# A recurrence over chunks of 16 tokens, behind a stage of projections: the data of its first two steps loaded during the projections' last tile

## What was changed

A pair of buffers (`Ahead`) lives through both stages. The projections use it as the second buffer of keys, queries, goals and q3; the last tile, of sequence 0, uses the first buffers. When the stores from the second buffers have landed, the keys and queries of steps 0 and 1 (with the keys of step 2) are loaded into it on SyncE's queue and the goals of the first eight steps on GpSimd's; at the end of the stage VectorE clears the part for the updating keys, and GpSimd loads those of steps 0 and 1. The recurrence waits for these and loads only the rest of tile 0. The unread matmuls become 16 ahead of the first step and 4 in it.

```diff
+class Ahead:
+
+
+
+
+    def __init__(self, nc, stack):
+        self.turned = stack.enter_context(nc.sbuf_tensor("ahead_turned", [P, 2 * NCH * KC * HG * TTT], F32))
+        self.plain = stack.enter_context(nc.sbuf_tensor("ahead_plain", [P, NCH * KC * (DH + 1)], F32))
+        self.in_KQ, self.in_te, self.cleared, self.in_kk = (nc.alloc_semaphore(name=f"ahead_{n}") for n in ("in_KQ", "in_te", "cleared", "in_kk"))
+        half = NCH * KC * HG * TTT
+        self.kT, self.qT = (self.turned[:, k * half:(k + 1) * half].rearrange("p (n g j t) -> p n g j t", n=NCH, g=KC, j=HG) for k in range(2))
+        self.te = self.plain[:, 0:HG * KC * (DH + 1)].rearrange("p (j g d) -> p j g d", j=HG, g=KC)
+        self.q3 = self.plain[:, HG * KC * (DH + 1):][:, 0:D]
+        KQ = B * (AHEAD + 1) * 2 * KC * HG * TTT
+        self.KQ = self.turned[:, 0:KQ].rearrange("p (b n k g t) -> p b n k g t", b=B, n=AHEAD + 1, k=2, g=KC)
+        self.kk = self.turned[:, KQ:KQ + AHEAD * KC * P].rearrange("p (n g j d) -> p n g j d", n=AHEAD, g=KC, j=HG)
+        self.goals = self.plain[:].rearrange("p (n g e) -> p n g e", n=NCH, g=KC)
+
+    def semaphores(self):
+        return [self.in_KQ, self.in_te, self.cleared, self.in_kk]
+
+    def steps_of(self, a, k, b):
+        width = KC * HG * TTT
+        src = a[("ks", "qs")[k]][b * P:(b + 1) * P, 0:(AHEAD + 1 - k) * width].rearrange("p (n w) -> p n w", w=width)
+        return self.KQ[:, b, k:, k].rearrange("p n g t -> p n (g t)"), src
+
+    def of_head(self, b, j):
+        return slice((b * HG + j) * TTT, (b * HG + j + 1) * TTT)
+
+    def goals_of_head(self, a, b, j):
+        src = a["te"][b * P:(b + 1) * P, :].rearrange("(n t) (j e) -> j t n e", t=TTT, j=HG)
+        return self.goals[self.of_head(b, j)].rearrange("t n g e -> t n (g e)"), src[j]
+
+    def keys_of_head(self, a, b, j):
+        src = a["kk"][b * HG * TTT:(b + 1) * HG * TTT, :].rearrange("(j t) (n d) -> j t n d", j=HG, d=DH)
+        return self.kk[self.of_head(b, j), :, :, j].rearrange("t n g d -> t (n g) d"), src[j][:, 0:AHEAD * KC]
+
+
+def lora_and_projections(nc, K, bank, a, ahead):
...
-    q3, kn, sq, sg = ph.sb2("q3", [P, D]), ph.sb2("kn", [P, D]), ph.sb2("sq", [P, D]), ph.sb2("sg", [P, D])
+    q3, kn, sq, sg = [ph.sb("q30", [P, D]), ahead.q3], ph.sb2("kn", [P, D]), ph.sb2("sq", [P, D]), ph.sb2("sg", [P, D])
...
-    te = ph.sb2("te", [P, HG, KC, DH + 1])
+    te = [ph.sb("te0", [P, HG, KC, DH + 1]), ahead.te]
...
-    qT, kT = ph.sb2("qT", [P, NCH, KC, HG, TTT]), ph.sb2("kT", [P, NCH, KC, HG, TTT])
+    qT, kT = [ph.sb("qT0", [P, NCH, KC, HG, TTT]), ahead.qT], [ph.sb("kT0", [P, NCH, KC, HG, TTT]), ahead.kT]
...
+            def load_ahead():
+                sp.wait_ge(s["stored"][1].sem, s["stored"][1].now(NT))
+                sp.wait_ge(s["stored"][0].sem, s["stored"][0].now(1))
+                for k in range(2):
+                    for q in range(B):
+                        sp.dma_start(*ahead.steps_of(a, k, q)).then_inc(ahead.in_KQ, 16)
...
+                if (b, i) == TILE_ORDER[-1]:
+                    load_ahead()
                 store_keys(b, i)
...
+                if before == TILE_ORDER[-2]:
+                    pool.wait_ge(s["te_out"][1].sem, s["te_out"][1].now(NT))
+                    pool.wait_ge(s["stored"][1].sem, s["stored"][1].now(NT))
+                    pool.wait_ge(s["te_out"][0].sem, s["te_out"][0].now(1))
+                    for q in range(B):
+                        for j in range(HG):
+                            pool.dma_start(*ahead.goals_of_head(a, q, j)).then_inc(ahead.in_te, 16)
+            pool.wait_ge(ahead.cleared, 1)
+            for q in range(B):
+                for j in range(HG):
+                    pool.dma_start(*ahead.keys_of_head(a, q, j)).then_inc(ahead.in_kk, 16)
...
+            dve.wait_ge(s["stored"][1].sem, s["stored"][1].now(NT))
+            nc.vector.memset(ahead.kk, 0.0).then_inc(ahead.cleared, 1)
...
-    STEPS, FIRST = ST * NI, 4
+    STEPS, FIRST, SECOND = ST * NI, AHEAD, 2 * AHEAD
...
-        return KQ[f][:, b, r, 0, g]
+        return (ahead.KQ if n <= FIRST else KQ[f])[:, b, r, 0, g]
 
     def queries(n, g, b):
         f, r = place(n)
-        return KQ[f][:, b, r + 1, 1, g]
+        return (ahead.KQ if n < FIRST else KQ[f])[:, b, r + 1, 1, g]
 
     def next_keys_and_queries(n, g, b):
         f, r = place(n)
-        return KQ[f][:, b, r + 1, :, g]
+        return (ahead.KQ if n < FIRST else KQ[f])[:, b, r + 1, :, g]
+
+    def updating_keys(n, g):
+        f, r = place(n)
+        return (ahead.kk if n < FIRST else kk[f])[:, r, g].rearrange("p j d -> p (j d)")
+
+    def goals(n):
+        f, r = place(n)
+        return (ahead.goals if n < ST else te[f])[:, r]
...
-            load_goals(0)
-            load_steps(0, FIRST)
+            load_steps(0, SECOND)
...
-            for j in range(HG):
-                pool.dma_start(*goals_of_head(0, 1, j)).then_inc(s["goals0"], 16)
             pool.wait_ge(cleared[0], 1)
             for b in range(B):
                 for j in range(HG):
-                    pool.dma_start(*keys_of_head(0, b, j)).then_inc(s["keys0"], 16)
+                    pool.dma_start(*keys_of_head(0, b, j, slice(FIRST, ST))).then_inc(s["keys0"], 16)
...
-                    act.dma_start(*steps_of(0, k, b, slice(0, FIRST + 1 - k))).then_inc(s["first"], 16)
+                    act.dma_start(*steps_of(0, k, b, slice(FIRST + 1 - k, SECOND + 1 - k))).then_inc(s["first"], 16)
...
-                    if n == 0:
-                        dve.wait_ge(s["goals0"], 16 * 4)
                 dve.wait_ge(done["t"][h], n + 1)
-                nc.vector.tensor_tensor(gw[:, heads(h)], t[:, heads(h)], te[f][:, r, heads(h), 0:DH], ALU.add).then_inc(done["gw"][h], 1)
+                nc.vector.tensor_tensor(gw[:, heads(h)], t[:, heads(h)], goals(n)[:, heads(h), 0:DH], ALU.add).then_inc(done["gw"][h], 1)
...
             def prepare(n, h):
                 if n == FIRST:
+                    pe.wait_ge(s["first"], 16 * 4)
+                if n == SECOND:
                     pe.wait_ge(*steps_landed(n))
...
-                if r == 0:
+                if n == 0:
+                    pe.wait_ge(ahead.in_kk, 16 * 8)
+                elif n == FIRST or n > FIRST and r == 0:
...
-            unread(bA[0], D, 30)
-            pe.wait_ge(s["first"], 16 * 4)
-            pe.wait_ge(in_te[0], 16 * 4)
-            pe.wait_ge(s["goals0"], 16 * 4)
-            unread(bA[0], D, 10)
+            unread(bA[0], D, 16)
+            pe.wait_ge(ahead.in_KQ, 16 * 4)
...
-                    if n == 0:
-                        unread(bS[1], D - GH * B * DH, 22 if h == 0 else 2)
+                    if n == 0 and h == 0:
+                        unread(bS[1], D - GH * B * DH, 4)
```

More of the change, by code:

```diff
@@ L28 @@
 SLOTS = 2 * P
+AHEAD = 2
 FULL = (B * L * TOP + MOE_E * (SLOTS - 1)) // SLOTS
@@ L685, in heads_of @@
     return t.rearrange("p (h d) -> p h d", h=H)
-def lora_and_projections(nc, K, bank, a):
+class Ahead:
[26 more added lines that the diff above has]
+def lora_and_projections(nc, K, bank, a, ahead):
     top = ExitStack()
@@ L1150, in lora_and_projections, with ttt_recurrence @@
     top.close()
-def ttt_recurrence(nc, K, bank, a):
+def ttt_recurrence(nc, K, bank, a, ahead):
     ST, NI = NCH, NT
-    STEPS, FIRST = ST * NI, 4
+    STEPS, FIRST, SECOND = ST * NI, AHEAD, 2 * AHEAD
     ph = Phase(nc, "ttt")
@@ L1177, in ttt_recurrence @@
     s2, sd, rs, r1, r2, re = (ph.sb(k, [P, HALVES, GH]) for k in ("s2", "sd", "rs", "r1", "r2", "re"))
-    s = {n: nc.alloc_semaphore(name=f"ttt_{n}") for n in ("consts", "first", "keys0", "goals0", "zero", "still", "eps", "w2", "s0")}
+    s = {n: nc.alloc_semaphore(name=f"ttt_{n}") for n in ("consts", "first", "keys0", "zero", "still", "eps", "w2", "s0")}
     done = {n: [nc.alloc_semaphore(name=f"ttt_{n}{h}") for h in range(HALVES)] for n in (
@@ L1229, in goals_landed, with keys_of_head @@
         f, turn = n // ST % 2, n // (2 * ST)
-        return in_te[f], 16 * 8 * (turn + f) + (1 - f) * 16 * 4
-    def keys_of_head(i, b, j):
+        return (ahead.in_te, 16 * 8) if n < ST else (in_te[f], 16 * 8 * (turn + f))
+    def keys_of_head(i, b, j, steps=slice(0, ST)):
         keys_src = a["kk"][(i * B + b) * R64:(i * B + b + 1) * R64, :].rearrange("(j t) (n d) -> j t n d", j=HG, d=DH)
-        return kk[i % 2][of_head(b, j), :, :, j].rearrange("t n g d -> t (n g) d"), keys_src[j]
+        return kk[i % 2][of_head(b, j), steps, :, j].rearrange("t n g d -> t (n g) d"), keys_src[j][:, steps.start * G:steps.stop * G]
     with nc.Block() as block:
@@ L1246, in load_goals @@
                         sp.wait_ge(done["u"][h], ST * (i - 1))
-                for b in range(B if i else 1):
+                for b in range(B):
                     for j in range(HG):
@@ L1403, in to_goal @@
                     dve.wait_ge(*goals_landed(n))
-                    if n == 0:
-                        dve.wait_ge(s["goals0"], 16 * 4)
```

(15 more changed lines are left out.)

## The computation

```python
def step(S, inp):                       # 64 chunks of 16 tokens
    qi, ki, vi, ei = inp
    kh = einsum('bchd,bhde->bche', ki, S)
    mu = mean(kh, -1); rstd = rsqrt(var(kh, -1) + EPS)
    kh_hat = (kh - mu) * rstd
    gw = (w * kh_hat + b - (vi - ki)) * w
    v_new = (gw - mean(gw) - kh_hat * mean(gw * kh_hat)) * rstd
    A = tril(einsum('bchd,bshd->bhcs', qi, ki)) * ei
    qh = einsum('bchd,bhde->bche', qi, S) - einsum('bhcs,bshe->bche', A, v_new)
    S = S - einsum('bchd,bche->bhde', ki * ei, v_new)
    return S, qi + ln(qh, w, b)
```

## The kernel as it stood

| what | before |
|---|---|
| median of three executions | 2557.6 us (2555.32 to 2567.89) |
| the profiled execution's own time | 2558.28 us |
| its span in the profile | 2556.5 us |
| PE, DVE, ACT, POOL busy | 86%, 61%, 44%, 36% of the span |
| mean granted TensorE clock | 0.926 |
| last store of the projections issued | 767.17 us from the span's start |
| first DMA of the recurrence issued | 773.26 us |
| first real matmul of the recurrence | 800.97 us |
| last matmuls of queries with the state | 1107.3 us |

### Its profile

The page is one execution under the profiler, slowest core; times in us unless marked ns, Lnnn a source line. Parts: engine busy times, 40 slices in busy tenths (PEclk is TensorE's granted clock), DMA queues, the critical chain, the costliest instruction groups (busy, mean ns, idle before and its releaser), DMA issues. The chain is left out here.

```text
span 2556.5 us, 58212 instructions
## 1 busy us (share of the span) xinstructions
PE 2199.3 (86%) x22743; PEld 1870.2 (73%) x22743; DVE 1571.0 (61%) x4450; ACT 1115.7 (44%) x2296; POOL 915.6 (36%) x802
## 2 busy tenths in 40 slices
PE   7999992899996999946789958999999999999920
PEld 6777772777765888834467748999998999998920
DVE  4545543566644999979766425565655565665657
ACT  4334332466661333324411105555555555555523
POOL 0000000122222111135202766565665566665611
PEclk9999995899997999979899978999999999999965
DMA  2101113255548567435310013423346423324157
GB/s 111 40 27 40 40 32 120 108 190 202 199 186 200 117 172 187 108 117 165 128 36 1 1 26 114 140 74 137 102 156 226 153 86 128 131 86 133 42 198 270
DMA packets 180907, 302.21 MB, mean 118 GB/s; under 512 B 63289, under 2 KB 123449, under 8 KB 170077
## 3 DMA queue, kind: packets, MB, share of 16 engines
q1 hardware_dynamic: 131869, 180.39, 22.0%
q0 software_dynamic: 44864, 116.20, 13.7%
q10 hardware_dynamic: 3984, 2.98, 0.5%
HBM read 298.56 MB, written 106.27 MB: 158 GB/s over the span
## 5 line engine op out<-in xcount | busy, mean ns | idle before, releaser
L91 PE MATMUL bank<-routed_xh,routed_guh 128*128 128x256 f32 (+1 forms) x1536 | 437.8, 285 | 27.7 <-DVE routed_xl L2346 27.7
L92 PE MATMUL bank<-routed_xh,routed_gul 128*128 128x256 f32 (+1 forms) x1536 | 437.5, 285 | 0.0
L93 PE MATMUL bank<-routed_xl,routed_guh 128*128 128x256 f32 (+1 forms) x1536 | 435.2, 283 | 0.0
L2380 DVE TENSOR_TENSOR routed_gul<-routed_guf,routed_guh 128x2816 fp32r<-128x2816 f32 x64 | 197.9, 3093 | 255.0 <-ACT routed_guh L2323 255.0
L91 PEld LDWEIGHTS bank<-routed_xh,routed_guh 128*128 128x128 f32 (+1 forms) x1536 | 280.6, 183 | 35.6 <-issue 33.2
L2264 POOL DMA_INDIRECT routed_x<-mid_x,routed_xi x132 | 275.4, 2086 | 55.5 <-issue 53.1
L93 PEld LDWEIGHTS bank<-routed_xl,routed_guh 128*128 128x128 f32 (+1 forms) x1536 | 282.2, 184 | 0.0
L92 PEld LDWEIGHTS bank<-routed_xh,routed_gul 128*128 128x128 f32 (+1 forms) x1536 | 280.5, 183 | 2.1
L2273 POOL DMA_INDIRECT mid_y<-routed_y,routed_yi x132 | 138.0, 1045 | 243.9 <-ACT routed_y L2339 221.4
L2333 ACT CAST routed_ih<-routed_sil 128x256 fp32r<-128x256 f32 (+1 forms) x192 | 78.0, 406 | 247.3 <-DVE routed_sil L2385 247.3
L2323 ACT CAST routed_guh<-routed_guf 128x2816 fp32r<-128x2816 f32 x64 | 163.4, 2553 | 40.2 <-DMA routed_guf<-in_GU,routed_wi 40.2
(11 more groups left out here) (465 smaller groups left out, 5851.8 us busy)
## 6 DMA issues: line engine op xcount, KB each, us to landing
last_y<-mid_y SPq DMA_DIRECT2D x16, 1536.0 KB, 9.6
mid_ks<-ffn_kT SPq DMA_DIRECT2D x16, 1024.0 KB
mid_qs<-ffn_qT SPq DMA_DIRECT2D x16, 1024.0 KB
ttt_KQ<-mid_ks SPq DMA_DIRECT2D x14, 1024.0 KB, 9.4
ttt_KQ<-mid_qs SPq DMA_DIRECT2D x14, 1024.0 KB, 10.9
mid_te<-ffn_te SPq DMA_DIRECT2D x16, 264.0 KB, 4.1
gla_xT<-in_xT SPq DMA_DIRECT2D x16, 256.0 KB, 3.2
gla_xt<-in_x SPq DMA_DIRECT2D x16, 256.0 KB, 2.9
```

Source lines behind the costliest of these rows:

```text
L91: pe.matmul(out, hi(c), whi(c), start=start and c == 0, stop=False, skip_group_check=True)
L92: pe.matmul(out, lo(c), whi(c), start=False, stop=False, skip_group_check=True)
L93: last = pe.matmul(out, hi(c), wlo(c), start=False, stop=stop and c == n - 1, skip_group_check=True)
L2380: nc.vector.tensor_tensor(gul[q][:].rearrange("p a c n -> p (a c n)"), guf[q][:], guh[q][:].bitcast(F32).rearrange("p a c n -> p (a c n)") ...
```

## On the chip

New time over old: 1.0748, so slower.

The kernel after takes 2751.32 us (median of 8, 2746.2 to 2755.89) against 2558.14 us (median of 8): a ratio of 1.0748, 95% interval 1.0732 to 1.0765. It is 193 us slower. The span in the profile is 2751.8 us, and TensorE's mean granted clock is 0.842, against 0.926 before. In all ten executions of the kernel after whose clock is on record it lies between 0.840 and 0.846.

The account below looks back on a forecast made before the run. The prediction took the recurrence's start to wait for first data, then TensorE to pace the steps. Gains of 20.5 and 0.6 us, less 1 for shared DMA and 1 for the clock, made 19 us: 2539 us, range 2533 to 2549.

Parts of the forecast that it names:

- The wait for the first data goes.: Recurrence start: with data loaded earlier, first real matmul at about 781.4 us, state update near 787.8 instead of 808.34, 20.5 less.
- GpSimd's clearing delays the first state update by about 2 us.: First state update: POOL clears until 787.44 us, then makes its operand in about 0.4, so near 787.8 instead of 785.6.
- The new loads hold back the stage's end by about 1 us.: End of the projections: the new loads share the DMA engines with the last stores, about 1 us taken off the gain.
- The idle 2 us may lower the clock, 1 us by expectation.: Before the first state update: TensorE's idle 2 us may lower its clock, 1 us by expectation taken off the gain.
- TensorE paces the steps as before: Recurrence after its first state update: TensorE still sets the pace of the steps; no gain or loss counted.
- The later loads should just be in time.: First steps of the recurrence: later loads of tiles 0 and 1 have less ahead of them; no cost counted.
- The strongest way to the other side: Loads for steps 2 to 8 become new waits eating the 21 us; stores and drain held back some 5 us: 2563 us.

## Afterwards

### Why the prediction was wrong

The main cause of the 193 us is TensorE's clock. The change brought idle stretches of 1.2 to 2.2 us into the first steps of the recurrence; behind one of them the granted clock fell from 1.00 to 0.50, and the recurrence's small matmuls never raised it again, so a half step took 4.09 instead of 2.34 us for some 500 us. Three runs show it. With both idle stretches taken away, and nothing else added, the kernel took 2538.49 us, a ratio of 0.9925 (0.9896 to 0.9954) to the kernel before. With one idle stretch of 2.01 us put into the kernel before, that one took 2762.85 us. With 22 unread matmuls added to the kernel after at step 4, behind the fall, it took 2552.1 us.

Point by point:

- **The wait for the first data goes.** Right. The first real matmul was forecast at 781.4 and came at 784.52 us; the first state update, forecast at 787.8, at 790.43 instead of 808.34. The saving was 17.9 us where 20.5 were forecast.
- **GpSimd's clearing delays the first state update by about 2 us.** Right: TensorE stood idle for it 1.23 us in the profiled execution of the kernel after, 2.1 and 2.2 us in two kernels that did not touch this place.
- **The new loads hold back the stage's end by about 1 us.** This term was too small: from the last store's issue to the recurrence's first DMA it was 6.1 us before (767.17 to 773.26) and 8.5 after (767.46 to 776.00); in kernels with the same early loads it was 8.5 to 10.6. So this term is 2.4 to 4.5 us. It explains nearly all of the 2.6 us by which the first state update came later than forecast. Which of the new loads or waits makes it was not tested.
- **The idle 2 us may lower the clock, 1 us by expectation.** This is the step that failed, together with the sentence that TensorE paces the steps as before. The possibility was seen, but it was priced at 1 us and cost 209 us in the recurrence. A price of 1 us fits only a short fall from which the recurrence recovers by itself. The window used for it, clock 0.58 over 11 us of idle time, shows a fall. Whether the clock comes back had to be asked too, and the same trace shows what stood before a rise: its two rises around this place, at about 780 and 800.4 us, both came under unread matmuls of 512 columns, and none under the recurrence's own matmuls. So nothing in the trace showed that these would bring it back. They did not: TensorE was busy 489.00 of 489 us, and the clock read 0.50.
- **The later loads should just be in time.** No named wait for a load stood in the kernel after. But TensorE stood idle 1.37 us with no named wait while the DMA engines were full (share 1.08, 346 GB/s). With GpSimd's clearing moved ahead of its loads the stretch was 1.44 us, and with the keys and queries of the second tile held back as well it was gone. That it was TensorE's instructions arriving late is a reading, not shown: one transfer of the instruction queue, about 20 KB, lies just ahead of it at 797.4 to 797.6 us.
- **The strongest way to the other side** was named as late loads, 2563 us. It was not that one: no wait for a load came, and the kernel took 2751.32 us.

The Trainium skill, "TensorE: Matmul & The Clock Gate", Part 1, "What's actually happening", says that "the default state is throttled, and activity releases the throttle". The trace of the kernel before agrees where the clock read 0.50 over an idle 10 us (764 to 774 us) and rose under the unread matmuls. It does not agree in the kernel after, where TensorE was busy 489.00 of 489 us by the profile and the clock stayed at 0.50. The measurement decides.

In the kernel before, 22 unread matmuls in step 0 kept TensorE busy from 803.94 to 808.05 us, over the time in which the first update was made (ready at 805.21 us). The change cut them to 4. Put back into the kernel after, the 22 and 2 gave 2540.9 us (one execution), about as much as the kernel that removes the idle stretches (2535.32 to 2539.4 us).

### What to carry to other kernels

Where a long stage of small matmuls runs at the full clock, ask what would bring the clock back if it fell. Where the stage's own matmuls do not, as here, a short idle stretch of TensorE at its start can have the price of the whole stage (here 193 and 208 us), not of the stretch. Look for such stretches on every engine that feeds TensorE, an unrelated clearing on GpSimd included, before matmuls that compute nothing are trimmed; or put a short dense burst (here 5.88 us) behind the risky part. Once an early stage is shortened, work that used to hide in its wait, here a 3.53 us clearing, comes onto the path.

### What the runs showed of the hardware that was not expected

- The recurrence has two steady states on the same instructions: clock 1.00 at 2.34 us a half step, and clock 0.50 at 4.09 us. The high one lasted 307 us, to the recurrence's last matmuls, in the kernel before. The low one lasted 536 us in the kernel after, 35 of them past the recurrence's end, and ended under the next stage's matmuls of 512 columns. TensorE's busy share in the profile is near 100% in both.
- Idle stretches of 1.37, 1.44, 2.01, 2.1 and 2.21 us were each followed by the fall; one of 1.23 us in the profiled execution of the kernel after was not. The length of one stretch does not tell the whole: at the recurrence's end in the kernel before, the clock fell at about 1107.6 us, just as an idle stretch of 1.58 us began, with some 0.3 us of idle time in the 3 us ahead of it. How long a stretch the clock survives was not measured.
- Half the clock did not double the half step: 4.09 to 2.34 is 1.75 times.
- A clearing on GpSimd and a cast on VectorE at the same time: the cast took 3.09 us beside the clearing of 3.51 us and ended 0.3 us behind it (777.89 and 777.62 us); without it, it took 0.43 us. The two were not tested alone.
